# A Mamba and FFN block on 8 cores: delta of four units spread by TensorE, row vectors spread by TensorE, and new orders on all engines

**Profile.** How to read it: one execution, slowest core, us unless ns; L and a number is a source line. 1 busy time by engine, 2 the same in 40 slices (tenths; PEclk the granted TensorE clock), 3 DMA queues, 4 the chain that set the end, 5 groups by cost and what they waited for, 6 DMA issues and landing times. The chain is left out here.

```text
span 179.0 us, 7154 instructions; the slowest of 8 cores (171.9 to 179.0 us)
## 1 busy us (share of the span) xinstructions
PE 151.3 (84%) x3074; PEld 118.8 (66%) x3074; DVE 130.1 (73%) x219; ACT 115.2 (64%) x263; POOL 95.1 (53%) x81
## 2 busy tenths in 40 slices
PE   7839969649729987999997667989999999999990
PEld 7638747428427645866485654665577888999990
DVE  2697499965039899998999989999989947170022
ACT  5425499960079958979986974898995121673340
POOL 6004470892008989999968174999935323010011
PEclk9975999985987999999999698799999999999999
DMA  2760795849911200374780000000000000001000
GB/s 68 136 166 5 208 210 161 218 99 185 255 52 48 81 7 6 106 179 125 140 170 4 4 0 4 4 4 4 5 4 5 0 4 0 0 0 33 0 0 29
DMA packets 7915, 12.21 MB, mean 68 GB/s; under 512 B 2044, under 2 KB 5444, under 8 KB 7884
## 3 DMA queue, kind: packets, MB, share of 16 engines
q1 hardware_dynamic: 7884, 11.76, 27.1%
HBM read 10.25 MB, written 1.25 MB: 64 GB/s over the span
## 5 line engine op out<-in xcount | busy, mean ns | idle before, releaser
L515 POOL TENSOR_TENSOR prod<-prod,c_rep 128x1024 f32<-128x1024 f32 (+1 forms) x38 | 74.0, 1966 | 29.7 <-DVE prod L838 23.3
L838 DVE TENSOR_TENSOR_SCAN prod<-decays,dbu 128x1024 f32<-128x1024 f32 (+1 forms) x32 | 62.6, 2004 | 10.4 <-ACT decays L631 7.7
L631 ACT ACTIVATE decays<-delta_rep,a_rep 128x255 f32<-128x255 f32 (+2 forms) x152 | 56.3, 452 | 21.3 <-issue 19.8
L898 PE MATMUL dbu<-b_on_diagonals,du_t 64*32 64x128 f32 x2048 | 40.1, 286 | 7.7 <-DVE prod L838 5.2
L898 PEld LDWEIGHTS dbu<-b_on_diagonals,du_t 64*32 64x32 f32 x2048 | 30.2, 110 | 19.5 <-DVE prod L838 10.1
L539 ACT ACT_TABLE_LOAD x21 | 26.9, 1283 | 1.1 <-PEq L1094 0.7
L445 POOL TENSOR_TENSOR rstd<-var_eps,minus_half 128x1 f32<-128x1 f32 (+1 forms) x14 | 8.5, 610 | 35.8 <-DVE var_eps L680 35.7
L992 PE MATMUL bank<-ident,du 128*64 128x128 f32 x128 | 11.2, 330 | 6.7 <-ACT du_t L594 4.7
L915 PE MATMUL y<-prod,fold 128*32 128x256 f32 (+1 forms) x320 | 15.9, 339 | 0.2 <-POOL prod L515 0.2
L992 PEld LDWEIGHTS bank<-ident,du 128*64 128x64 f32 x128 | 8.9, 166 | 8.7 <-ACT du_t L594 5.4
L831 DVE TENSOR_TENSOR_SCAN prod<-decays,state_between_stretches,dbu 128x128 f32<-128x128 f32 x32 | 12.7, 458 | 0.8 <-ACT decays L631 0.6
(11 more groups left out here) (110 smaller groups left out, 195.4 us busy)
## 6 DMA issues: line engine op xcount, KB each, us to landing
delta_rep<-delta_rows SPq DMA_DIRECT2D x28, 128.0 KB, 4.0
h_t<-in_h_t_dram SPq DMA_DIRECT2D x4, 512.0 KB
c_rep<-c_rows SPq DMA_DIRECT2D x16, 128.0 KB, 4.3
delta_rows<-delta SPq DMA_DIRECT2D x7, 128.0 KB
w_t<-in_w_t_dram SPq DMA_DIRECT2D x3, 256.0 KB, 6.8
x_tok<-in_x_dram SPq DMA_DIRECT2D x2, 128.0 KB, 3.0
in_t<-in_in_t_dram SPq DMA_DIRECT2D x2, 128.0 KB, 2.8
z_t<-in_in_t_dram SPq DMA_DIRECT2D x1, 256.0 KB, 5.7
```

What stands on the lines that cost most here:

```text
L515: nc.gpsimd.tensor_tensor(state(u), state(u), CR[:, s, d, :, l:l + n], ALU.mult).then_inc(pool_prod_ready, 1)
L631: i_ = act_fn(DA[:, u % NDA, pitch * k + 1:pitch * k + 1 + hi - lo], delta_, ACT.Exp, scale=AR[:, NR * q + r, k:k + 1])
L838: nc.vector.tensor_tensor_scan(h_, a_, b_, 0.0, ALU.mult, ALU.add).then_inc(scan_done, 1)
L898: i_ = mm(o, DUT[rows, q, g, DW * r:DW * (r + 1)], DG[rows, d, g, j:NS // 2:NJ, :], start=True, stop=True)
```

**Starting point.**

- time, median of 2 runs: 182.47 us (181.31 to 183.64)
- profiled execution: its own time: 180.86 us
- its span on the slowest core (core 6): 179.0 us
- spans of the eight cores: 171.9 to 179.0 us
- PE busy: 151.3 us (84%)
- DVE busy: 130.1 us (73%)
- ACT busy: 115.2 us (64%)
- POOL busy: 95.1 us (53%)
- L752, one set of diagonals on DVE: 2279 ns
- L838, one scan of 1024 columns on DVE: 2004 ns
- L515, one product on POOL: 1966 ns
- mean granted TensorE clock, of the eight cores: 0.922 to 0.966

**Reference program.**

```python
x = x + layernorm(attn(layernorm(x)))      # x: (16, 256, 128)
x = x + layernorm(ffn(layernorm(x)))

# attn: a Mamba forwards (fw) and one on the reversed sequence (bw), then
#   out = concat([fw + x, bw + x]) @ proj_w.T + proj_b, layernorm with ln_w, ln_b
# one Mamba:
xi, z = split(x @ in_w.T)                  # 256 channels each
u = silu(causal_conv4(xi) + conv_b)
dt, B, C = split(u @ xproj_w.T)            # 8, 16, 16
delta = softplus(dt @ dt_w.T + dt_b)
h[t] = exp(delta[t] * A) * h[t-1] + delta[t] * B[t] * u[t]     # 256 channels x 16 states, 256 steps
y = sum_n(h * C) + u * Dp
out = (y * silu(z)) @ out_w.T

# ffn: ternary weights w and scale vectors s
h = silu(x @ w1.T * w1_s) * (x @ w2.T * w2_s)                  # 512
h = gelu(h @ h1.T * h1_s); h = gelu(h @ h2.T * h2_s); out = h @ w3.T * w3_s
```

**Change tried.** Delta of units 2 and 3 comes from TensorE as well (`rep0` and `rep1`, two units each), and the eight DMAs of `rep_direct` are gone. The rows ln_w, ln_b, proj_b and w3_s are loaded onto one partition, and TensorE spreads them with a column of ones into the tile Y, from which ScalarE copies them; before, four DMAs wrote them to 128 partitions each. Product 35 goes from VectorE to GpSimd. Three `warm` steps run matmuls of zeros. Every ORDER is new: among other moves, the convolutions of f1 come after scan1 and scan6 on VectorE, both sets of diagonals of f0 are made on VectorE ahead of scan0, `rep01` is the first of the loads of spread delta and comes ahead of `c01` and `cl01`, and in the FFN part b2 ends before b1. The number of scans, products, decays and matmuls of the layers stays.

```diff
-NEAR = 2
+NEAR = 4
...
-ON_DVE = (35, 39)
+ON_DVE = (39,)
...
-    "pe": steps("f0:xT taps f0:in1 f0:in0 f0:in3 f0:in2 f0:bt0 f0:xd0 we f0:dt1 f0:xd1 f0:dt0 f1:xT f0:dt3 f1:in2 f1:in3 "
-                 "f0:dt2 f0:dut0 f1:in0 f1:in1 f0:rep_delta f0:dut1 dbu0 dbu1 f0:z0 f0:z1 f0:z3 dbu2 f0:z2 dbu3 dbu4 f0:bt1 "
-                 "f0:dut2 f1:xd1 dbu5 f1:xd0 f0:dut3 dbu6 f1:dt0 f1:dt3 dbu7 sums0 dbu8 dbu9 f1:dt1 dbu10 sums1 dbu11 dbu12 "
...
-    "act": steps("tables_exp f0:xT a_exp tables_silu f0:silu_u1 f0:silu_u0 f0:silu_u3 f0:xd0 f0:bt0 f0:silu_u2 "
-                 "tables_softplus f0:sp1 f0:xd1 f0:sp0 f1:xT f0:sp2 f0:sp3 tables_silu f1:silu_u2 tables_exp f0:dut0 decay0 "
-                 "decay1 f0:dut1 decay2 decay3 tables_silu f0:silu_z3 f0:silu_z2 f0:silu_z1 f1:silu_u1 f1:silu_u3 f0:silu_z0 "
-                 "f1:silu_u0 tables_exp decay4 f0:dut2 decay5 f1:xd1 f1:xd0 decay6 f0:dut3 decay7 decay8 decay9 decay10 "
...
-    "dve": steps("f0:stats f0:aggr f0:var f0:norm tap_cols fold f0:conv1 f0:conv0 f0:conv3 f0:conv2 f1:stats f1:aggr f1:var "
-                 "f1:norm d_diag we f0:du1 p12 f1:conv2 f1:conv3 a_neg f1:conv0 f1:conv1 scan0 scan1 scan2 scan3 f0:diag1 "
-                 "scan4 scan5 scan6 scan7 gate0 scan8 scan9 scan10 gate1 scan11 scan12 f1:diag0 scan13 scan14 scan15 scan16 "
-                 "gate2 scan17 scan18 f1:diag1 gate3 f1:du2 scan19 scan20 b0:stats_a b0:aggr_a b0:var_a scan21 scan22 "
...
-    "pool": steps("f0:rstd w3 f1:rstd f0:du0 f0:diag0 f0:du3 f0:du2 prod0 prod1 prod2 prod3 prod4 prod5 prod6 prod7 prod8 "
-                 "prod9 prod10 f1:du0 prod11 prod12 f1:du3 f1:du1 prod13 prod14 prod15 prod16 prod17 prod18 prod19 prod20 "
...
-    "sp": steps("c00 ffn5 dstore01 ffn1 cl00 ffn4 ffn0 rep_direct c01 dstore03 ffn3 cl01 affine dstore02 ffn2 rep01 rep02 "
-                 "rep03 c10 c11 cl10 dstore10 dstore12 dstore13 rep10 rep13 dstore11 rep11 rep12 cl11 out0 out1 out2"),
+    "pe": steps("taps f0:xT f0:in1 warm8 f0:in0 f0:z2 f0:in3 f0:in2 f0:z3 rows warm5 f0:xd0 f0:bt0 we f0:dt0 f0:dt1 f0:xd1 "
+                 "f0:dut0 f0:rep0 f0:bt1 dbu0 f1:xT dbu1 f0:dt3 f0:dt2 f0:rep1 f1:in0 f1:in1 dbu2 dbu3 f0:dut1 f0:dut3 "
+                 "f0:dut2 dbu4 f1:xd0 dbu5 dbu6 f1:in2 f0:z1 f1:in3 sums0 f1:dt1 f1:dt0 dbu7 f0:z0 dbu8 f1:z2 f1:z3 warm1 "
+                 "dbu9 dbu10 sums1 dbu11 f1:xd1 dbu12 f1:dt3 f1:dut0 f1:dt2 dbu13 f1:dut1 dbu14 dbu15 f1:bt0 sums2 f1:bt1 "
...
+    "act": steps("f0:xT f0:silu_u1 f0:silu_z2 f0:silu_u0 f0:silu_z3 rows f0:xd0 f0:silu_u3 f0:silu_u2 tables_softplus f0:sp0 "
+                 "f0:sp1 tables_exp a_exp f0:xd1 f0:dut0 decay0 decay1 tables_softplus f1:xT f0:sp3 f0:sp2 tables_exp decay2 "
+                 "decay3 decay4 tables_silu f1:silu_u1 f1:silu_u0 tables_exp f0:dut1 decay5 f0:dut3 f0:dut2 decay6 f1:xd0 "
+                 "decay7 decay8 decay9 tables_softplus f1:sp1 f1:sp0 tables_silu f1:silu_u2 f1:silu_z3 f0:silu_z1 f0:silu_z0 "
+                 "f1:silu_u3 f1:silu_z2 tables_exp decay10 decay11 decay12 f1:xd1 decay13 decay14 decay15 tables_softplus "
...
+    "dve": steps("fold f0:stats f0:aggr f0:var f0:norm tap_cols d_diag f0:conv1 f0:conv0 f0:conv3 f0:conv2 f0:diag0 f0:du0 "
+                 "f1:stats f1:aggr p12 f1:var f0:du1 a_neg we f1:norm f0:diag1 scan0 scan1 f1:conv1 f1:conv0 scan2 scan3 "
+                 "scan4 scan5 scan6 f1:conv2 f1:conv3 scan7 scan8 gate0 scan9 scan10 gate1 scan11 scan12 scan13 scan14 "
+                 "scan15 f1:diag0 gate2 f1:diag1 scan16 gate3 scan17 scan18 b0:stats_a b0:aggr_a b0:var_a scan19 b0:centre "
...
+    "pool": steps("f0:rstd f1:rstd prod0 f0:du3 prod1 w3 f0:du2 prod2 prod3 prod4 prod5 prod6 f1:du0 f1:du1 prod7 prod8 prod9 "
+                 "prod10 prod11 prod12 prod13 prod14 f1:du3 prod15 f1:du2 prod16 prod17 prod18 b0:rstd_a prod19 prod20 "
...
+    "sp": steps("rows ffn4 ffn3 ffn0 c00 w3 dstore01 ffn1 cl00 rep01 dstore02 dstore03 ffn2 rep02 c01 ffn5 cl01 c10 rep03 "
+                 "dstore11 cl10 rep11 c11 dstore10 cl11 dstore12 rep10 dstore13 rep12 rep13 out0 out2 out1"),
...
-        lnw, lnb, pb, w3row = (sb(n, [128, C]) for n in ("lnw", "lnb", "proj_b_rows", "w3_s_rows"))
+        row_in, ones = sb("rows_as_loaded", [1, 4, C]), sb("ones", [1, 128])
+        row_all = sb("rows_on_all_partitions", [128, 4, C])
+        lnw, lnb, pb, w3row = (row_all[:, i, :] for i in range(4))
...
-                done(eng, "pe", "f0:rep_delta")
-            elif u < NR:
-                eng.wait_ge(rep_first[u - NEAR], 16 * NJ)
+                done(eng, "pe", f"f0:rep{u // 2}")
...
-            def rep_direct():
-
-                done(sp, "act", "f0:sp0")
-                for r in range(NEAR, NR):
-                    for j in range(NJ):
-                        sp.dma_start(REP[DW * j:DW * (j + 1), 0, 0, r, :],
-                                     DEL[DW * r:DW * (r + 1), 0, 0, :]).then_inc(rep_first[r - NEAR], 16)
...
-                if step == "affine":
-                    load(lnw[:, :], w["ln_w"].to_broadcast([128, C]), w_affine)
-                    load(lnb[:, :], w["ln_b"].to_broadcast([128, C]), w_affine)
-                    load(pb[:, :], w["proj_b"].to_broadcast([128, C]), w_affine)
+                if step == "rows":
+                    for i, name in enumerate(("ln_w", "ln_b", "proj_b", "w3_s")):
+                        load(row_in[:, i, :], w[name], w_rows)
+                elif step == "w3":
+                    load(w3T[:, :, :], w["w3_t"], w_w3)
...
+                if step == "rows":
+
+                    done(act, "pe", "rows")
+                    act_fn(row_all[:, :, :].rearrange("p i c -> p (i c)"), Y[:, :, :].rearrange("p a l -> p (a l)"),
+                           ACT.Copy).then_inc(sem_, 1)
+                    return
...
-                delta_ = psum("f0:rep_delta")[:, L * u + lo:L * u + hi] if u < NEAR else REP[:, s, q, r, lo:hi]
+                delta_ = psum(f"f0:rep{u // 2}")[:, L * (u % 2) + lo:L * (u % 2) + hi] if u < NEAR else REP[:, NQ * s + q - 1, r, lo:hi]
...
+                if step == "rows":
+
+                    pe.wait_ge(w_rows, 64)
+                    pe.wait_ge(ones_ok, 1)
+                    mm(Y[:, :, :].rearrange("p a l -> p (a l)"), ones[:, :], row_in[:, :, :].rearrange("p i c -> p (i c)"),
+                       start=True, stop=True).then_inc(sem_, 1)
...
-                elif kind == "rep_delta":
+                elif kind == "rep":
 
                     pe.wait_ge(picked, 1)
                     done(pe, "act", "f0:sp0")
-                    for r in range(NEAR):
-                        i_ = mm(o[:, L * r:L * (r + 1)], pick[:, r, :, :].rearrange("p j d -> p (j d)"),
-                                DEL[:, 0, 0, :], start=(r == 0), stop=(r == NEAR - 1))
+                    for r in range(2):
+                        i_ = mm(o[:, L * r:L * (r + 1)], pick[:, 2 * n + r, :, :].rearrange("p j d -> p (j d)"),
+                                DEL[:, 0, 0, :], start=(r == 0), stop=(r == 1))
                 elif kind == "bt":
...
+            def warm(step):
+
+                if PE_ORDER.index(step) > PE_ORDER.index("rows"):
+                    done(pe, "act", "rows")
+                summed = [s_ for s_ in PE_ORDER[:PE_ORDER.index(step)] if s_[:4] == "sums"]
+                if summed:
+                    pe.wait_ge(gated, len(summed))
+                nothing = zeros[:, :].rearrange("p (a l) -> p a l", a=1).to_broadcast([128, 2, 128])
+                for _ in range(2):
+                    mm(Y[:, 1, :].rearrange("p (a l) -> p a l", a=2), zeros[:, :], nothing, start=True, stop=True)
```

More of the change, by code:

```diff
@@ L112, in stream @@
         return step[:2]
-    return "setup" if step in ("a_exp", "a_neg", "p12", "d_diag", "we", "fold", "w3", "taps", "tap_cols") else "scan"
+    return "setup" if step in ("a_exp", "a_neg", "p12", "d_diag", "we", "fold", "w3", "taps", "tap_cols", "rows") else "scan"
 def value(engine, step):
@@ L218, in sem @@
             return ctx.enter_context(nc.semaphore(name))
-        REP = sb("delta_rep", [128, SEQS, NQ, NR, L])
+        REP = sb("delta_rep", [128, SEQS * NQ - 1, NR, L])
         CR = sb("c_rep", [128, SEQS, 2, NK, L])
@@ L274, in psum @@
             bank = (BANKS if rounds is BANK_ROUNDS else TAIL_BANKS)[i % banks]
-            n = 2 * L if "rep_d" in step or "dut" in step else columns(step).stop - columns(step).start
+            n = 2 * L if ":rep" in step or "dut" in step else columns(step).stop - columns(step).start
             return bank[:, :, :].rearrange("p a l -> p (a l)")[:, n * place:n * (place + 1)]
@@ L314, in build @@
         padded, w_z = sem("padded"), sem("w_z")
-        w_front, w_comb, w_w3, w_affine, w_ffn = (sem(n) for n in ("w_front", "w_comb", "w_w3", "w_affine", "w_ffn"))
+        w_front, w_comb, w_w3, w_rows, w_ffn = (sem(n) for n in ("w_front", "w_comb", "w_w3", "w_rows", "w_ffn"))
+        ones_ok = sem("ones_ok")
```

(36 more changed lines are left out.)

**Forecast.** The prediction took VectorE to set the pace from scan0 to the last scan: 5 us earlier plus 13.5 of gap less 8 of convolutions, less about 1 for waits, left about 9.5 us: 173.0 us, between 168.0 and 178.5.

**Outcome.** The kernel now needs 1.2% more time.

The changed kernel takes 184.1 us (median of 11 runs, 182.99 to 193.04), the kernel before in the same comparison 182.32 us (median of 10, 180.83 to 185.71). The ratio is 1.012, with a 95% interval of 1.007 to 1.017: a little slower. The profiled execution took 181.78 us; its slowest core is core 5, and its span 180.0 us.

A forecast was written before the change was run, and what follows sets the result against it.

The forecast's parts named there:

- The hole between scan3 and scan4 comes from SyncE's order and closes: VectorE's 13.5 us gap before scan4, read as a wait for SyncE's late loads for units 4 to 7, was expected to close.
- The rival case: Idle at 38 to 50 us is kept, such as by FFN weights' transfer rate; time about 181 us; within 2% given 0.10.
- Scan0 starts near 25 us, 5 us earlier: Start of the scans: with f1's convolutions moved behind it, scan0 was to start about 5 us earlier than 29.73 us.
- About 1 us for small waits among the scans: Scan stretch: about 1 us taken off for waits where convolutions stop the supply of products and GpSimd has no slack.
- The four convolutions of f1 cost 8 us among the scans: Scan stretch on VectorE: four convolutions of 2.0 us each, moved from ahead of scan0, were to lengthen it by 8 us.
- The FFN part shifts as a whole: After the last scan: the FFN part was to stay bound by TensorE and move as a whole.

**Why the prediction was wrong.**

The forecast was 173.0 us, about 9.5 us faster; the kernel became 1.2% slower, 184.1 against 182.32 us. The main cause is TensorE, for whose own delays the forecast had hardly a term. One is on every core: among the new steps are two matmuls of zeros, meant to keep the clock up, that wait until VectorE has gated the first sums, and dbu9 stands behind them, so scan9 starts 3.3 to 4.1 us late. With this step alone taken out of the changed kernel the time was 180.29 us, 3.8 us less. The other is on one core: TensorE ran at half clock from 12 to 26 us and scan0 came at 32.85 us. With that step out and four more matmuls of zeros put in where TensorE waits for z_t (the weights of z) in the start, all eight cores kept the full clock there, scan0 came by 27.6 us, and the time was 175.45 us.

Each time against the kernel before in its own comparison, the changed kernel is 1.8 us slower (184.1 against 182.32) and, without the two faults, 5.0 us faster (175.45 against 180.46). In ratios that is 1.012 and 0.987, in the slowest spans of the profiles 180.0 and 173.8 us. So the two together are worth 4.6 us (an estimate, 2.5% of 182.32) to 6.8 us, and by spans and ratios the larger part of it is the step ahead of dbu9: 4.2 of 6.2 us, and from 1.012 to 0.993. The medians, each against its own comparison, give each of the two 3.4 us.

- **The hole between scan3 and scan4 comes from SyncE's order and closes.** Right that it closes: it shrank from 13.5 us to 1.6 on the slowest core. In the kernel before, moving just those loads ahead of the C and row loads brought decay4 from 50.35 to 41.24 us and the median from 181.93 to 175.75 us. But the order is not the whole reason. The first of the loads went out at 34.6 to 35.8 us on all cores, and the hole was 8.2 us on one core and 13.5 on another. The forecast counted the slowest core's 13.5 us. The rival case, that the hole stays because the FFN weights load slowly, did not come true.
- **Scan0 starts near 25 us, 5 us earlier.** Wrong, and the largest miss. The eight cores had 25.9 to 32.9 us; the fastest are near the forecast, but the time is that of the slowest core, and there scan0 came 3.1 us later than before. Its TensorE was granted 0.51 of the full clock from 12 to 26 us after an idle wait of 3.10 us for z_t, which the new order had put ahead of the inputs of the last two convolutions. The forecast added up VectorE's work ahead of scan0 and had no term for TensorE's waits or clock there.
- **About 1 us for small waits among the scans.** Wrong. VectorE waited 7.0 us in all for dbu ahead of its scans on the slowest core, against 2.6 before, and 7.9 to 9.6 us on the other seven, against 0.7 to 4.5. 3.3 us of it (4.08 on core 7) is the one wait ahead of scan9, behind the two matmuls of zeros. Their step was named in the diff and its wait stands in the code; the forecast gave it no term.
- **The four convolutions of f1 cost 8 us among the scans.** Right for the changed kernel, where each pair takes 3.8 us between two scans. In the kernel before with the loads for unit 4 early, moving one pair and the z products brought 176.66 us against 175.75, at ratios of 0.986 and 0.987, so there it cost little or nothing that these runs can tell.
- **The FFN part shifts as a whole.** Right. From the end of the last scan to the end of the span it is 37.6 us before and 37.5 after.

The sum on the slowest cores: scan0 3.1 later, the gap 11.9 less, convolutions 7.6 more, other waits for dbu 2.8 more (7.0 less 2.6 less the 1.6 counted in the gap), product 35 about 0.7 less (an estimate from the 0.69 us of product 39, the same shape, on VectorE). That gives 0.9 us later; the last scan ended 1.0 us later, 142.5 against 141.5. The forecast had it 9.5 us earlier. The slow start is not the whole story, though: core 7 kept the full clock in the start, and there scan0 came 3.15 us earlier and the gap was 9.8 us shorter, but other waits for dbu rose by 4.9 us, and its last scan ended only 0.6 us earlier than before.

With both faults out, 175.45 us lies inside the forecast range, but the gain of 5.0 us is half of the 9.5. In that profile scan0 came 3.3 us earlier on the slowest core and not 5, and VectorE still waited 5.8 us in all for dbu, against 2.6 before, so the term for small waits stays too low even then.

On the clock, the Trainium skill, page "TensorE: Matmul & The Clock Gate", section "Part 1: The HAM clock gate", says that the hardware looks at TensorE's activity in a window that runs freely and does not start anew with the kernel. The traces agree in so far as the same instructions lost the clock for the whole stretch on core 5, for a part of it on cores 1 and 2 (0.91 and 0.90), and not at all on the other five. Those three had the longest waits for z_t, 3.00 to 3.23 us. Why core 5 lost most, with 3.10, stays open.

That the wait for z_t is what takes the clock is not shown. The filler shortened the wait and gave TensorE more to do at once. And a shorter wait was enough elsewhere: 2.5 us for z_t on the core that ran at 0.53 once the step ahead of dbu9 was out, and, with two z products moved out of the start, 1.2 to 2.5 us for the row loads while all eight cores had 0.76 to 0.88. Each of these is one profiled execution.

Also open is how much each of the two early steps of zeros is worth. Without any such step, five of eight cores lost the clock for much of the start, and the time was 178.41 us, lower than the 180.29 with the early two in. Of the timed executions only mean clocks are known, not in which stretch they lost them. With only the step ahead of dbu9 out, the ten executions fell into a group of 175.3 to 177.5 us and one of 180.2 to 181.4. The profiled one had a core with the slow start and still took 177.5 us, so the upper group must hold more than that start. This is why the filler's worth is open: 4.8 us from median to median, 3.4 with each median taken against its own comparison, 1.5 us against the lower group.

**What to carry to other kernels.**

Matmuls that are there only to keep TensorE's clock up need an output tile that no one else is using: whatever they wait for, everything behind them on TensorE waits for too. Here a filler that waited for a gate held one scan up by 3.3 to 4.1 us on every core. A filler without a wait, put into a DMA wait, let all eight cores keep the clock in the one execution that was profiled, and gained 1.5 to 4.8 us, depending on which executions are compared. Where all cores must finish, read a start on every core: with the same order in the start one core in eight had the half clock in two profiled kernels, not the same core both times, and it cost 5.9 us at scan0 in the changed one. And look for holes in the order of DMA issues first: one step moved in it brought the kernel before to 175.75 us, as far as the whole rework came with its two faults taken out (175.45; both have a ratio of 0.987).

**What the runs showed of the hardware.**

- A granted clock of about half for 14 us cost the core some 6 us at scan0 (32.85 against 26.97 us), of which only 2.6 are left at the end of the span (180.0 against 177.4 us). On the way the slowed core's VectorE waited less for dbu, 7.0 against 9.6 us, and in 26 to 60 us it had a clock of 0.95, the other 0.88.
- Times of one kernel can fall into two groups by the clock of a single core: 175.3 to 177.5 and 180.2 to 181.4 us for the kernel with the step of zeros ahead of dbu9 taken out, with clocks of 0.940 to 0.954 and 0.914 on the slowest core.
- Taking work off TensorE can leave the start no earlier: with two z products moved out of the start of the changed kernel, all eight cores ran at half clock for a part of it, and the earliest scan0 went from 25.9 to 26.5 us, while the latest came 4.1 us earlier.
- Loads issued at nearly the same time can be of use at very different ones: in the kernel before, loads issued at 35.2 and 35.4 us on two cores let decay4 start 9.3 and 15.0 us later.
